# Padding each expert's rows to 64 with split tiles in 64-column halves of the array, in a macaron network's expert mixtures

## The edit

Rows are padded to 64 instead of 128. The first 64 rows of each expert go to the fixed upper half (partitions 64 to 127) of a tile of its own; of the rest, as many whole 128-row tiles are made as fit into `FULL` (28 in f0, 24 in f1), and what then remains, in pieces of 64, goes to the listed lower halves of the same split tiles (8 and 16). That makes 36 and 40 tiles, 152 in the four mixtures. In a split tile every `up` and `down` matmul becomes two, each with 64 rows of the tile as its 64 columns of weights in the array, with an expert of its own; they alternate between the halves. Split tiles are worked in pairs, `up` of both and then `down` of the two before. Their rows come by two DMAs. The lists and the slots are computed by more DVE instructions, and the loops of ACT, DVE and SP are unrolled.

```diff
+def rows_due(m, j, q):
+    return turns(j + 1, q) + sum(1 for i in range(q, j + 1, R) if i >= m.FULL)
+def list_chunks(m):
+    full = [(0, i, min(LINE, m.FULL - i), i) for i in range(0, m.FULL, LINE)]
+    return full + [(1, 0, m.E, m.FULL)]
...
-        self.TILES = (2 * T + (P - 1) * experts) // P
+        self.FULL = -(-((2 * T - 1) // HALF - experts) // 2)
+        self.TILES = self.FULL + experts
...
+                    if j < m.FULL:
+                        sp.dma_start(xs[q], x_rows[bass.ds(rows[0][j], P), :]).then_inc(s["row_in"][q].sem, 16)
+                    else:
+                        e = j - m.FULL
+                        sp.dma_start(xs[q][HALF:P, :], x_rows[e * SPACE:e * SPACE + HALF, :]
+                                     ).then_inc(s["row_in"][q].sem, 16)
+                        sp.dma_start(xs[q][0:HALF, :], x_rows[bass.ds(rows[1][e], HALF), :]
+                                     ).then_inc(s["row_in"][q].sem, 16)
...
+                def split_pair(a):
+                    b = a + 1
+                    silu(a)
+                    silu(b)
+                    y(a - 2)
+                    if b + 2 < m.TILES:
+                        xT(a + 2)
+                        xT(b + 2)
+                    y(a - 1)
...
+                def whose(j):
+                    if j < m.FULL:
+                        return [(slice(0, P), bass.ds(chosen[0][j], 1))]
+                    e = j - m.FULL
+                    return [(slice(0, HALF), bass.ds(chosen[1][e], 1)), (slice(HALF, P), slice(e, e + 1))]
+                def up(j):
+                    q = j % R
                     pe.wait_ge(*s["r_xT"](j + 1))
-                    if after(j, 2):
+                    if j >= 2:
                         pe.wait_ge(*s["r_hid"](j - 1))
                     for k in range(KD):
-                        last = pe.matmul(bank[2 + q % 2][:, 0:2 * m.H], xsT[q % 2][:, k, :],
-                                         L["w13"][:, k, bass.ds(e, 1), :], start=(k == 0), stop=(k == KD - 1))
+                        for lanes, e in whose(j):
+                            last = pe.matmul(bank[2 + q % 2][lanes, 0:2 * m.H], xsT[q % 2][:, k, lanes],
+                                             L["w13"][:, k, e, :], start=(k == 0), stop=(k == KD - 1))
                     last.then_inc(s["r_up"].sem, 1)
...
-                        last = pe.matmul(bank[6 + q % 2][:, 0:D], hT[q % 2][0:kp, k, :],
-                                         L["w2"][k][:, bass.ds(e, 1), :], start=(k == 0), stop=(k == len(m.KH) - 1))
+                        for lanes, e in whose(j):
+                            last = pe.matmul(bank[6 + q % 2][lanes, 0:D], hT[q % 2][0:kp, k, lanes],
+                                             L["w2"][k][:, e, :], start=(k == 0), stop=(k == len(m.KH) - 1))
                     last.then_inc(s["r_down"].sem, 1)
...
+                    up(j)
+                    for chunk in list_chunks(m):
+                        if chunk[3] and chunk[3] == j + 3:
+                            experts(*chunk)
+                    xT(j + 2)
+                    if j >= 1:
+                        hid(j - 1)
                     if j >= 2:
-                        down(j - 2, (q - 2) % R, None)
+                        down(j - 2)
+                def split_pair(a):
+                    b = a + 1
+                    up(a)
+                    up(b)
+                    if a == m.FULL:
+                        hid(a - 1)
+                    down(a - 2)
+                    if a > m.FULL:
+                        down(a - 1)
+                    if b + 2 < m.TILES:
+                        xT(a + 2)
+                        xT(b + 2)
+                    if a == m.FULL:
+                        down(a - 1)
+                    hid(a)
+                    hid(b)
...
                def tile_lists():
+                    full, half = f_tilf[:, 0, 0:E], f_tilf[:, 1, 0:E]
+                    own, rest, base, pick, prod = f_own[:, 0:E], f_rest[:, 0:E], f_base[:, :, 0:E], f_pick[:, :, 0:E], f_prod[:, :, 0:E]
+                    chain(dve.scalar_tensor_tensor(f_cnt[:, 0:E], carry(NG), -1.0, region[:, 0:E], ALU.add, ALU.subtract))
+                    dve.tensor_scalar(f_til[:, 0, 0:E], f_cnt[:, 0:E], 7, None, ALU.arith_shift_right)
+                    chain(dve.tensor_scalar(f_til[:, 1, 0:E], f_cnt[:, 0:E], 6, None, ALU.arith_shift_right))
+                    chain(dve.tensor_scalar(f_tilf[:, :, 0:E], f_til[:, :, 0:E], 0.0, None, ALU.max))
+                    chain(dve.tensor_tensor_scan(f_cum[:, 1:E + 1], ones[:, 0:E], full, 0.0, ALU.mult, ALU.add))
+                    chain(dve.tensor_scalar(f_bound[:, 0, 0:E + 1], f_cum[:, 0:E + 1], float(m.FULL), None, ALU.min))
+                    chain(dve.tensor_tensor(own, f_bound[:, 0, 1:E + 1], f_bound[:, 0, 0:E], ALU.subtract))
+                    chain(dve.scalar_tensor_tensor(rest, own, -2.0, half, ALU.mult, ALU.add))
+                    dve.scalar_tensor_tensor(base[:, 0, :], past_first[:, 0:E], 1.0 / P, f_bound[:, 0, 0:E], ALU.mult, ALU.subtract)
+                    chain(dve.tensor_tensor_scan(f_bound[:, 1, 1:E + 1], ones[:, 0:E], rest, float(2 * m.FULL), ALU.mult, ALU.add))
+                    dve.tensor_scalar(f_past[:, :, 0:E + 1], f_bound[:, :, 0:E + 1], tokens[:, 0:1], None, ALU.is_lt)
+                    chain(dve.scalar_tensor_tensor(base[:, 1, :], past_first[:, 0:E], 1.0 / HALF, f_bound[:, 1, 0:E], ALU.mult, ALU.subtract))
+                    dve.tensor_tensor(pick, f_past[:, :, 0:E], f_past[:, :, 1:E + 1], ALU.subtract)
+                    chain(dve.scalar_tensor_tensor(base[:, 1, :], own, 2.0, base[:, 1, :], ALU.mult, ALU.add))
+                    chain(dve.scalar_tensor_tensor(prod, base, lane_of[:, 0:1], pick, ALU.add, ALU.mult))
+                    chain(dve.tensor_reduce(f_list[:, 0:2], prod, AX.X, ALU.add))
+                    chain(dve.tensor_tensor(prod, pick, iota[:, 0:E].unsqueeze(1).broadcast_to((P, 2, E)), ALU.mult))
+                    dve.tensor_reduce(f_list[:, 2:4], prod, AX.X, ALU.add).then_inc(s["listed"].sem, 1)
...
                 def close_slots():
                     flat = "p a b -> p (a b)"
-                    tiles_f, cum, base = f_tilf[:, 0:E], f_cum[:, 0:E], f_base[:, 0:E]
-                    si = closed_slots[:, :, :].rearrange(flat)
-                    chain(dve.tensor_tensor(base, cum, tiles_f, ALU.subtract))
-                    chain(dve.scalar_tensor_tensor(base, region[:, 0:E], -1.0 / P, base, ALU.mult, ALU.add))
-                    for k in range(2):
-                        chain(dve.tensor_tensor(every, oh[k], base.unsqueeze(1).broadcast_to((P, NTT, E)), ALU.mult))
-                        chain(dve.tensor_reduce(f_adj[:, k, :], every, AX.X, ALU.add))
-                    dve.scalar_tensor_tensor(si, f_adj.rearrange(flat), float(P), f_slotf.rearrange(flat),
-                                             ALU.mult, ALU.add).then_inc(s["closed"].sem, 1)
+                    si, adj = closed_slots[:, :, :].rearrange(flat), f_adj.rearrange(flat)
+                    edge, level = f_edge[:, 0:E, :], f_level[:, 1:3 * E + 1].rearrange("p (e k) -> p e k", k=3)
+                    wide = f_wide[:, 0:2 * NTT * 3 * E].rearrange("p (i b) -> p i b", b=3 * E)
+                    def over_slots(ap):
+                        return ap.unsqueeze(1).broadcast_to((P, 2 * NTT, 3 * E))
+                    dve.memset(f_level[:, 0:1], 0.0)
+                    dve.tensor_copy(edge[:, :, 0], region[:, 0:E])
+                    dve.tensor_copy(edge[:, :, 1], past_first[:, 0:E])
+                    dve.tensor_copy(level[:, :, 0], at_first[s["kind"]][:, :])
+                    dve.scalar_tensor_tensor(level[:, :, 1], f_bound[:, 0, 0:E], float(P), past_first[:, 0:E], ALU.mult, ALU.subtract)
+                    chain(dve.scalar_tensor_tensor(edge[:, :, 2], f_own[:, 0:E], float(P), past_first[:, 0:E], ALU.mult, ALU.add))
+                    dve.tensor_tensor(wide, f_slotf.rearrange(flat).unsqueeze(2).broadcast_to((P, 2 * NTT, 3 * E)),
+                                      over_slots(f_edge[:, 0:E, :].rearrange("p e k -> p (e k)")), ALU.is_ge)
+                    chain(dve.scalar_tensor_tensor(level[:, :, 2], f_bound[:, 1, 0:E], float(HALF), edge[:, :, 2], ALU.mult, ALU.subtract))
+                    chain(dve.tensor_tensor(f_rise[:, 0:3 * E], f_level[:, 1:3 * E + 1], f_level[:, 0:3 * E], ALU.subtract))
+                    chain(dve.tensor_tensor(wide, wide, over_slots(f_rise[:, 0:3 * E]), ALU.mult))
+                    chain(dve.tensor_reduce(adj, wide, AX.X, ALU.add))
+                    chain(dve.tensor_tensor(adj, adj, f_slotf.rearrange(flat), ALU.add))
+                    chain(dve.tensor_copy(si, adj))
+                    chain(dve.tensor_scalar(f_hi.rearrange(flat), si, 6, None, ALU.arith_shift_right))
```

(95 more changed lines are left out.)

127 lines of the change are left out of this document (59 added, 68 removed).

## The program it belongs to

```python
def _L0_ffn_ref(x, gate_w, router_bias, W1, W3, W2, sw1, sw3, sw2):   # E = 8, K = 2, INTER = 176
    scores = jax.nn.sigmoid(jnp.einsum('td,ed->te', X, gate_w))
    _, idx = jax.lax.top_k(scores + router_bias[None, :], K)
    w = jnp.take_along_axis(scores, idx, axis=1)
    w = w / jnp.clip(jnp.sum(w, axis=-1, keepdims=True), 1e-12)
    gate_full = jnp.zeros((T, E), dtype=w.dtype).at[jnp.arange(T)[:, None], idx].set(w)
    h1 = jnp.einsum('td,edh->eth', X, W1)
    h3 = jnp.einsum('td,edh->eth', X, W3)
    y = jnp.einsum('eth,ehd->etd', jax.nn.silu(h1) * h3, W2)
    out = jnp.einsum('etd,te->td', y, gate_full)
    shared = jnp.einsum('th,dh->td', silu(X @ sw1.T) * (X @ sw3.T), sw2)
    return (out + shared).reshape(B, S, D)
...
x = x + 0.5 * _L0_ffn_ref(_layernorm(x), ...)
x = x + _L0_attn_ref(_layernorm(x), ...)
x = x + 0.5 * _L0_ffn_ref(_layernorm(x), ...)
x = x + 0.5 * _L1_ffn_ref(_layernorm(x), ...)
x = x + _L1_attn_ref(_layernorm(x), ...)
x = x + 0.5 * _L1_ffn_ref(_layernorm(x), ...)
```

## Where the time went without the edit

| | |
|---|---|
| time, 3 runs | 876.4 us median (876.32 to 879.66) |
| the profiled execution | 874.5 us, span 872.7 us, mean granted PE clock 0.959 |
| busy share | PE 89%, PEld 63%, DVE 57%, ACT 48%, POOL 34% |
| chain that ended last | PE 66%, DVE 17%, ACT 6%, issue 4%, DMA 3% |
| of the chain, by line | L1004 (`up`) 19%, L1025 (`down`) 12%, L898 (`shared_up`) 10%, L984 (`xT`) 4%, L1015 (`hid`) 3% |
| 75 to 175 us and 335 to 435 us (f0's tiles) | PE busy 98.78 us of each 100 |

### Profiler output for the unedited kernel

The page is one execution under the profiler, slowest core; times in us unless marked ns, Lnnn a source line. Parts: engine busy times, 40 slices in busy tenths (PEclk is TensorE's granted clock), DMA queues, the critical chain, the costliest instruction groups (busy, mean ns, idle before and its releaser), DMA issues.

```text
span 872.7 us, 14545 instructions
## 1 busy us (share of the span) xinstructions
PE 775.0 (89%) x3982; PEld 552.1 (63%) x3982; DVE 501.5 (57%) x1737; ACT 419.9 (48%) x1020; POOL 299.5 (34%) x316
## 2 busy tenths in 40 slices
PE   5999999989898999999973899998899885999991
PEld 2446777754465446777752478887677663578881
DVE  4566332368857656323369662237898866662247
ACT  3822334317743812333336345553788777245550
POOL 0571433300000570443406717551011133617560
PEclk9999999999999999999985799999999998899996
DMA  8843333189999723333186245536000011245528
GB/s 294 260 151 109 114 103 100 55 273 371 342 344 344 247 103 108 110 109 97 55 309 258 104 127 180 154 107 213 1 1 2 1 50 48 89 140 178 157 100 292
DMA packets 102364, 135.26 MB, mean 155 GB/s; under 512 B 11366, under 2 KB 90726, under 8 KB 101734
## 3 DMA queue, kind: packets, MB, share of 16 engines
q1 hardware_dynamic: 87894, 95.05, 33.8%
q0 software_dynamic: 14400, 39.34, 12.7%
HBM read 56.23 MB, written 78.12 MB: 154 GB/s over the span
## 4 chain that ended last, share of the span: by engine, by line
PE 66%; DVE 17%; ACT 6%; issue 4%; DMA 3%; POOL 2%; SPq 1%; DVEq 0%; POOLq 0%; ACTq 0%
PE bank L1004 19%; PE bank L1025 12%; PE bank L898 10%; PE bank L984 4%; PE bank L1015 3%; PE bank L911 3%; PE bank L1070 2%; DVE X L1298 2%; DVE X L1302 2%; PE bank L838 2%; DVE st L1316 2%; PE bank L1121 2%; POOL slot_rows L508 2%; PE bank L1189 1%; DMA Y<-f_result_rows 1%
## 5 line engine op out<-in xcount | busy, mean ns | idle before, releaser
L508 POOL DMA_INDIRECT f_result_rows<-arena x172 | 164.9, 958 | 225.1 <-ACT arena L661 124.0
L508 POOL DMA_INDIRECT slot_rows<-XN,slots x128 | 123.8, 967 | 238.6 <-DVE slots L1427 179.3
L1004 PE MATMUL bank<-w,arena 128*128 x688 | 202.6, 417 | 0.7 <-ACT arena L648 0.7
L1628 DVE COPY arena<-bank 88x128 f32<-88x128 f32 (+1 forms) x250 | 65.2, 285 | 213.7 <-PE bank L1015 213.5
L1004 PEld LDWEIGHTS bank<-w,arena 128*128 128x128 f32 x688 | 129.3, 190 | 31.4 <-issue 1.6
L1025 PE MATMUL bank<-w,arena 88*128 (+1 forms) x500 | 136.5, 381 | 0.0
L898 PE MATMUL bank<-XT,f_s 128*128 128x512 f32 (+1 forms) x256 | 117.6, 607 | 2.8 <-DMA f_s<-in_f_s 1.2
L655 ACT ACTIVATE arena<-bank 128x128 f32<-128x128 f32 (+1 forms) x172 | 50.8, 295 | 116.6 <-PE bank L1004 116.6
L661 ACT ACTIVATE arena<-bank 128x256 f32<-128x256 f32 x172 | 65.9, 383 | 73.3 <-PE bank L1025 72.6
L1025 PEld LDWEIGHTS bank<-w,arena 88*128 88x128 f32 (+1 forms) x500 | 81.4, 190 | 5.6 <-issue 0.8
L898 PEld LDWEIGHTS bank<-XT,f_s 128*128 128x128 f32 (+1 forms) x256 | 46.0, 187 | 57.6 <-issue 53.3
(11 more groups left out here) (165 smaller groups left out, 1097.7 us busy)
## 6 DMA issues: line engine op xcount, KB each, us to landing
slot_rows<-zeros SPq DMA_DIRECT2D x16, 2176.0 KB, 18.0
arena<-slot_rows SPq DMA_DIRECT2D x172, 128.0 KB, 2.1
XN<-f_result_rows SPq DMA_DIRECT2D x32, 256.0 KB, 5.5
Y<-f_result_rows SPq DMA_DIRECT2D x32, 256.0 KB, 6.1
w<-in_f_w SPq DMA_DIRECT2D x1, 4096.0 KB, 16.2
w<-in_f_w SPq DMA_DIRECT2D x1, 2816.0 KB
f_result_rows<-arena POOLq DMA_INDIRECT x172, 2.6
X<-in_x SPq DMA_DIRECT2D x4, 512.0 KB, 5.8
```

The costliest lines, as they stand in the source:

```text
L508: pool.indirect_dma_start(out=dst, out_offset=bass.IndirectOffsetOnAxis(ap=idx, axis=0), in_=src, in_offset=None).then_inc(done.sem, 16)
L1004: last = pe.matmul(bank[2 + q % 2][:, 0:2 * m.H], xsT[q % 2][:, k, :], L["w13"][:, k, bass.ds(e, 1), :], start=(k == 0), stop=(k == KD - 1))
L1628: last = dve.tensor_copy(hT[q % 2][0:kp, k, :], bank[4 + q % 2][0:kp, k * P:(k + 1) * P])
```

## Expected

PE was taken to bound the kernel in the expert tiles. 876.4 - 37.8 + 4.5 + 4 + 9 + 2 = 858.1, with 2 us for the clock 860 us; 80% range 849 to 871.

## On the chip

Run time went down by 1.6%.

| | before | after |
|---|---|---|
| runs | 877.8 us median of 4 (876.3 to 879.7) | 862.6 us median of 4 (857.1 to 867.2) |
| ratio | | 0.9839, 95% interval 0.9806 to 0.9873 |
| profiled execution | 874.5 us, span 872.7 | 867.2 us, span 865.3 |
| mean granted PE clock | 0.959 | 0.942 |

What follows compares the result with a forecast made beforehand.

Steps and rivals of the forecast that it cites:

- the number of tiles: Expert tiles of f0 and f1: 3 fewer per f0 stage, 7 per f1 stage, 37.8 us less, all on the path.
- the halves run side by side: Split tiles' `up` and `down`: half-width matmuls overlap as in attention; a group of halves costs about 0.15 us extra.
- strongest way to a slower kernel: Split tiles: halves run in turn, `up` and `down` paid twice, some 73 us more, about 930 us; slower given 0.07.
- Halves and pairs: Split tiles: half-width groups in 24 pairs about 4.5 us; less room for ACT and DVE in pairs, 4 us over four stages.
- DVE's longer work ahead of f1's tiles: `close_slots` in f1: about 5 us more DVE work, slack some 1.5 us; counted 4.5 us per f1 stage, 9 in all.
- the clock: PE's clock may be lower after its longer idle: 2 us for the whole kernel.
- the longer tile list: f0 ahead of the tiles: other PE work hides DVE's growth; the list costs about 1 us per stage, 2 in all.

## Looking back

### Why the prediction was right, and where its terms were off

The forecast was 860 us, in a range of 849 to 871; measured were 862.6. **The main cause of the gain is the number of tiles**: 152 in place of 172, on an engine that was busy in 98.8 of every 100 us of the tile stretches. The forecast put 37.8 us on this, by periods of 2.49 and 1.63 us per tile. With the tile counts alone set to 36 and 40 the old kernel took 835.4 us, 41 less, 40.0 of them in the tiles: the full period of each, and 2.2 us more.

**That the halves run side by side** was read from attention, where 8 half-width records took 1.01 us against 0.86 for 4 full ones. It holds: with one half of each split tile left out, `up` of a pair took 1.94 us against 1.95 with both. What I believed later of the reason, that neighbouring instructions have to go to different halves, did not hold. Issuing all of one half ahead of the other changed the time of a pair's `up` only from 1.95 to 2.07 us and the total not at all (862.9 us), so alternating instructions are not what lets them overlap. The forecast's strongest way to a slower kernel, halves in turn at 930 us, did not come about.

**Halves and pairs** were put at 4.5 and 4 us, 8.5 together; measured are 40.0 - 29.0 = 11 us. With full-width matmuls in the split tiles 4 us of it vanish, so the halves were sized right; 7 stay, so the pairs were put 3 us too low. A pair's next `up` waits for ACT's copy of rows that PE has only just transposed, 0.37 us in each f1 pair. The gain of working in pairs is small for the same reason: with the split tiles worked one at a time the kernel took 864.8 us.

**DVE's longer work ahead of f1's tiles** was put at 4.5 us per stage, and the clock at 2 us for the whole kernel. (About 5 us of longer work less 1.5 of slack, the forecast's own figures, give 3.5; the further 1 us had no source.) The mechanism was right: three operations over 1536 elements, 5.27 us, delay the multiply for which PE's last shared unit waits, 4.2 and 4.0 us in the two stages. The term that was too small is the clock. After the wait the granted clock fell to 0.50, and that unit took 6.7 us in the first stage and 5.4 in the second in place of 3.4. With the wait filled by idle transposes it took 3.7 in both, and the stretch ahead of the tiles took 2.9 and 1.7 us less. So of the 7.6 and 5.0 us that the two f1 stages lost, 4.7 and 3.3 are DVE's work, 8.0 in place of 9, and 4.6 the clock. With that multiply and the copy of the lists ahead of the long operations the changed kernel took 853.2 us, 0.9708 of the kernel before in place of 0.9839. Three added operations of the same length, whose results nobody uses, cost the old kernel 11 us.

**In f0** the longer tile list was put at 1 us per stage; the second stage's lists came 0.6 us later, and from the lists to the first tile each stage took 2.0 us more. Of these 0.3 us are left in kernels where the clock did not fall, which makes 0.9 with the 0.6; the rest, 1.7 us in each stage, is the clock, 0.52 and 0.63 right after the longer idle stretch, where it was 1.00 before. In the profile the clock so cost 8.0 us ahead of the tiles (4.6 and twice 1.7), not 2. With one shared unit moved ahead of the lists the changed kernel took 853.8 us. The old kernel gains from this too and took 870.6, 0.9915 of its time.

**Not foreseen** was that attention, which nothing changed, would take between 127.6 and 133.2 us from kernel to kernel, 3.8 us more in the profile after than in that before; the profiles at the high end had a granted clock of 0.6 to 0.8 around its start. With about the same wait of PE just ahead of attention, 2.38 and 2.20 us, the clock stayed at 1.00 in the kernel with one half of each split tile left out and fell in the one with the idle transposes. The sum of the measured terms, 877.8 - 40.0 + 11 + 16.6, is 865.4 without attention; the median of 862.6 lies 3 us below, within this unrest, for the terms come from the slowest of the four executions. That the forecast came within 3 us is luck in part: it had 2.2 us too little of gain in the tiles that fall away, and too little of cost, 2.5 us for halves and pairs and 3.6 for the stretches ahead of the tiles. These partly cancel, and executions faster than the profiled one hide the rest. What makes the clock fall at attention's start in some executions and not in others stays open.

### What to carry to other kernels

When work is cut on the busiest engine, the full period of what is cut is gained; look for the price in the bookkeeping ahead of it, in the longest operation that stands before something which the busy engine waits for, and move it behind: two such moves, with no work taken away, brought this kernel from 862.6 to 847.7 us. Price an added wait of the matmul engine at its own length plus a slow clock that may follow it, and read the term in the stretch where it acts, since stretches that nobody changed moved the total by as much.

### What the runs showed of the hardware that was not expected

- Two halves of the array overlap even when four matmul records of the first are issued before those of the second: 2.07 us for 16 records in f1, 1.95 when alternating, 1.94 for 8 records of one half alone. The 0.12 us are the later start of the second half, 0.13 us after the first.
- A change between half and full width costs about 0.15 us each way where nothing else is waited for (`xT` 0.37 against 0.22 us, `down` 1.01 against 0.87). In the pairs, where the first `up` waits for ACT anyway, entering costs nothing that can be seen: in f0 `up` took 2.52 us with halves and 2.53 in the kernel with full-width split tiles, in f1 1.95 and 1.99.
- The granted clock was at 1.00 or at 0.50; a value in between is the mean of a window that holds both. The wait of 4.2 us was followed by 0.50; filled with 36 transposes it was not. Equal waits did not always end alike: after 2.04 us ahead of f0's lists the clock fell in the changed kernel and stayed in the one with full-width split tiles, and at attention's start two windows of 10 us with 7.6 and 7.4 us of PE work had 0.70 and 1.00. The Trainium skill, TensorE: Matmul & The Clock Gate, Part 1: The HAM clock gate, says that the moment of the change to the full clock varies between runs. Here it is the fall that comes in one kernel and stays out in another, so that f0 pieces of equal work took 19.4 and 21.1 us; that would fit, but the sentence does not cover it, and no run isolates it.
